# A fused attention and feed-forward layer: transposes, mask and bias moved off TensorE

### What does this kernel compute?

```python
xn = layernorm(x)                                  # x: (16, 4096, 1024), float32
x = x + attention(xn) + feed_forward(xn)

# attention: 8 heads of 64, windows of 128 rows, each looks at the window before, itself and the one after
xn = xn * ln_g + ln_b
qk, v = split(xn @ w_qkv.T)                        # queries and keys share one projection
bq = rotate(qk * 64 ** -0.5) ; bk = rotate(look_around(qk)) / scale
sim = einsum('bwie,bwje->bwij', bq, bk)            # 128 x 384 per window and head
sim = where(farther than 128 positions, or outside the sequence, NEG, sim)
out = softmax(sim) @ look_around(v)
attention = out @ w_out.T                          # 512 -> 1024

# feed forward: activations in 8-bit steps per row, weights in {-1, 0, 1} times a mean
h = silu(act_quant(xn) @ quant(w_gate).T) * (act_quant(xn) @ quant(w_up).T)   # 1024 -> 4096
feed_forward = act_quant(h) @ quant(w_down).T                                  # 4096 -> 1024
```

### What does the change do?

The exponentials and the attention result are transposed by DMA (eight and two transfers a tile) and no longer by TensorE with copies by ScalarE. The score matmuls no longer add a mask; VectorE adds it in PSUM ahead of the row maximum. The projection's bias is no longer a matmul; VectorE adds it as it takes the projection out of PSUM, and ScalarE makes only the swapped halves. The two PSUM banks that the transposes had become score banks, four in all. The scores of heads 0 to 3 now lie in the gate/up phase, those of 4 to 7 in the first four of twelve steps of the down phase, the values in the last eight. The moments of tile t + 2 move from the down phase to chunk 6 of the gate/up phase, its scale's refinement to chunk 0 of the next. One buffer of rows serves both transposes of the normalised tile.

```diff
-        exp_sb = [sb(f"exp{i}", [128, 384], BF16) for i in range(3)]
-        expT = [sb(f"expT{i}", [128, 384], BF16) for i in range(2)]
+        exp_sb = [sb(f"exp{i}", [128, 384], BF16) for i in range(4)]
+        expT = [sb(f"expT{i}", [128, 384], BF16) for i in range(4)]
...
-        pS = [st.enter_context(nc.psum_tensor(f"pS{i}", [128, 512], F32)) for i in range(2)]
-        pT = [st.enter_context(nc.psum_tensor(f"pT{i}", [128, 1024], BF16)) for i in range(2)]
+        pS = [st.enter_context(nc.psum_tensor(f"pS{i}", [128, 512], F32)) for i in range(4)]
...
+
+            def turn_exp(tp, h):
+                i = 8 * tp + h
+                cs = windows(tp)
+                span = slice(cs[0] * 128, (cs[-1] + 1) * 128)
+                e.wait_ge(Sx, i + 1)
+                if i >= 4:
+                    e.wait_ge(Tav, i - 3)
+                e.dma_start_transpose(out=blocks(expT[h % 4][:, span]),
+                                      in_=exp_sb[h % 4][:, span]).then_inc(LdE[h % 4], 16)
+
+            def turn_attn(tp, half):
+                part = slice(half * 256, (half + 1) * 256)
+                e.wait_ge(Vatt, 2 * tp + half + 1)
+                if tp:
+                    e.wait_ge(Tout, tp)
+                e.dma_start_transpose(out=blocks(attnT[:, part]), in_=attn_tm[:, part]).then_inc(LdA[half], 16)
...
                     e.dma_start(out=xr[t % 2][:], in_=x_in[rows(t), :]).then_inc(LdR[t % 2], 16)
+                if 1 <= t <= NT:
+                    for h in range(NH):
+                        turn_exp(t - 1, h)
+                        if h == 6:
+                            turn_attn(t - 1, 0)
...
-                        e.wait_ge(Sqk, t)
+                        e.wait_ge(Vqk, t)
                 elif t:
-                    e.wait_ge(Sv, t)
+                    e.wait_ge(Vv, t)
                 cols = slice(half * 512, (half + 1) * 512)
                 for k in range(8):
-                    e.matmul(out=pS[half][:], lhsT=xn2T[:, k * 128:(k + 1) * 128],
-                             rhs=wqkv_sb[:, k, cols], start=(k == 0), stop=False)
-                mm = e.matmul(out=pS[half][:], lhsT=onesrowb[:], rhs=beff[0:1, cols],
-                              start=False, stop=True)
+                    mm = e.matmul(out=pS[half][:], lhsT=xn2T[:, k * 128:(k + 1) * 128],
+                                  rhs=wqkv_sb[:, k, cols], start=(k == 0), stop=(k == 7))
                 mm.then_inc(Tv if half else Tqk, 1)
 
...
                     e.wait_ge(Vrot, tp + 2 if 2 in cs else tp + 1)
                     if tp + 1 < NT:
-                        e.wait_ge(Sqk, tp + 2)
-                elif h == 1:
-                    if tp + 1 < NT:
-                        e.wait_ge(Sv, tp + 2)
-                else:
-                    e.wait_ge(Sx, 8 * tp + h - 1)
-                out = pS[h % 2]
+                        e.wait_ge(Vqk, tp + 2)
+                elif h == 1 and tp + 1 < NT:
+                    e.wait_ge(Vv, tp + 2)
+                elif h >= 4:
+                    e.wait_ge(Sx, 8 * tp + h - 3)
+                elif tp:
+                    e.wait_ge(Sx, 8 * (tp - 1) + h + 5)
                 for c in cs:
-                    mm = e.matmul(out=out[:, c * 128:(c + 1) * 128],
+                    mm = e.matmul(out=pS[h % 4][:, c * 128:(c + 1) * 128],
                                   lhsT=qrot[tp % 2][c][:, h * 128:(h + 1) * 128],
                                   rhs=krot[(tp + c - 1) % 3][:, h * 128:(h + 1) * 128],
-                                  start=True, stop=(c == 1))
-                    if c == 0:
-                        mm = e.matmul(out=out[:, 0:128], lhsT=ident[:], rhs=tabs["mask0"][:],
-                                      start=False, stop=True)
-                    if c == 2:
-                        mm = e.matmul(out=out[:, 256:384], lhsT=ident[:], rhs=tabs["mask2"][:],
-                                      start=False, stop=True)
...
             def values(tp, h):
                 cs = windows(tp)
-                e.wait_ge(Se, 8 * tp + h + 1)
+                i = 8 * tp + h
+                e.wait_ge(LdE[h % 4], 16 * (i // 4 + 1))
                 if h == 0 and 2 in cs:
-                    e.wait_ge(Sv, tp + 2)
...
-                e.wait_ge(Sat, tp + 1)
                 for nb in range(2):
                     for k in range(4):
+                        if nb == 0 and k % 2 == 0:
+                            e.wait_ge(LdA[k // 2], 16 * (tp + 1))
                         mm = e.matmul(out=bank(nb), lhsT=attnT[:, k * 128:(k + 1) * 128],
...
             project(0, 0)
             project(0, 1)
-            shares = [0, 7, 14, 21, 28, 34, 40, 46, 52, 58, 64]
+
...
             for t in range(NT + 1):
...
                 for n in range(8):
                     if t < NT:
                         gate(t, n)
-                    if n == 7 and tp >= 0:
-                        scores(tp, 0)
+                    if n >= 4 and tp >= 0:
+                        scores(tp, n - 4)
                     if t < NT:
                         up(t, n)
                 if tp >= 0:
-                    for s in range(10):
-                        if s <= 6:
-                            scores(tp, s + 1)
+                    for s in range(12):
                         down(tp, shares[s], shares[s + 1])
-                        if 1 <= s <= 8:
-                            turn_exp(tp, s - 1)
-                        if s >= 2:
-                            values(tp, s - 2)
+                        if s < 4:
+                            scores(tp, s + 4)
+                        if s >= 4:
+                            values(tp, s - 4)
                 if t + 1 < NT:
                     project(t + 1, 0)
-                if tp >= 0:
-                    turn_attn(tp)
-                if t + 1 < NT:
...
-                    e.wait_ge(Te, i - 2)
-                e.activation(out=exp_sb[i % 3][:, lo:hi], in_=pS[h % 2][:, lo:hi], func=AF.Exp,
-                             bias=nmax[i % 3][:], scale=1.0).then_inc(Sx, 1)
-
-            def move_exp(tp, h):
...
-                src = next_bank()
-                e.wait_ge(Tat, tp + 1)
-                e.copy(out=attnT[:], in_=src[:, 0:512]).then_inc(Sat, 1)
+                if i >= 4:
+                    e.wait_ge(LdE[h % 4], 16 * (i // 4))
+                e.activation(out=exp_sb[h % 4][:, lo:hi], in_=pS[h % 4][:, lo:hi], func=AF.Exp,
...
                             decode_xq(t + 1)
                 if tp >= 0:
-                    soften(tp, 0)
-                    for h in range(1, NH):
+                    for h in range(NH):
                         soften(tp, h)
-                        move_exp(tp, h - 1)
-                        if h == 6 and t + 2 < NT:
-                            norm_scale(t + 2)
-                    move_exp(tp, NH - 1)
-                elif t + 2 < NT:
+                if t + 2 < NT:
                     norm_scale(t + 2)
                 if t + 1 < NT:
-                    move_qk(t + 1)
-                if tp >= 0:
-                    move_attn(tp)
...
                     op.then_inc(Vwa, 1)
-            e.tensor_copy(out=beff[:], in_=pF[0:1, 0:1024]).then_inc(Vbe, 1)
+            e.tensor_copy(out=bias[0:1, :], in_=pF[0:1, 0:1024]).then_inc(Vbe, 1)
+            e.wait_ge(Tbe, 9)
...
                 cs = windows(tp)
                 lo, hi = cs[0] * 128, (cs[-1] + 1) * 128
-                i = 8 * tp + h
-                e.wait_ge(Tsim, i + 1)
-                if i >= 3:
-                    e.wait_ge(Sx, i - 2)
-                e.tensor_reduce(out=nmax[i % 3][:], in_=pS[h % 2][:, lo:hi], axis=AX.X, op=OP.max,
+                out = pS[h % 4]
+                e.wait_ge(Tsim, 8 * tp + h + 1)
+
+                if cs == [0, 1]:
+                    chained(e.tensor_tensor(out=out[:, 0:128], in0=out[:, 0:128],
+                                            in1=mask[:, 0:128], op=OP.add))
+                elif cs == [1, 2]:
+                    chained(e.tensor_tensor(out=out[:, 256:384], in0=out[:, 256:384],
+                                            in1=mask[:, 128:256], op=OP.add))
+                elif len(cs) == 3:
+                    outer = out[:].rearrange("p (w n) -> p w n", n=128)[:, 0:3:2, :]
+                    chained(e.tensor_tensor(out=outer, in0=outer,
+                                            in1=mask[:].rearrange("p (w n) -> p w n", n=128),
+                                            op=OP.add))
+                settle()
+                e.tensor_reduce(out=nmax[:, h:h + 1], in_=out[:, lo:hi], axis=AX.X, op=OP.max,
                                 negate=True).then_inc(Vmax, 1)
 
             def weigh(tp, half):
...
+                if tp:
+                    e.wait_ge(LdA[half], 16 * tp)
...
                     op0=OP.mult, op1=OP.mult).then_inc(Vatt, 1)
+
+            def take_qk(t):
+                if t == 0:
+                    e.wait_ge(Vbe, 2)
+                else:
```

(145 more changed lines are left out.)

47 lines of the change are left out of this document (10 added, 37 removed).

### Where does the old version spend its time?

One profiled execution on the slowest core, in us unless ns is written; L12 is line 12 of the kernel. 1 busy time (PEld: TensorE's weight loads), 2 busy tenths in 40 slices (PEclk: granted clock), 3 DMA queues, 4 the chain that ended last, 5 costly groups with the idle time before them and its releaser, 6 DMA issues.

```text
span 3691.6 us, 60285 instructions; the slowest of 8 cores (3689.2 to 3691.6 us)
## 1 busy us (share of the span) xinstructions
PE 3348.7 (91%) x19756; PEld 1643.6 (45%) x19756; DVE 2231.3 (60%) x3901; ACT 1521.3 (41%) x2433; POOL 0.2 (0%) x4
## 2 busy tenths in 40 slices
PE   1002999999999999999999999999999999999998
PEld 0001444444454444444454444444454444444454
DVE  5998655655566555655565555655566555655563
ACT  0001444444444444444444444444444444444443
POOL 0000000000000000000000000000000000000000
PEclk6556999999999999999999999999999999999998
DMA  7773232333223232333333232333223332333221
GB/s 253 250 250 108 59 69 54 73 75 66 61 61 75 66 69 55 73 74 67 61 61 75 69 70 52 71 75 67 61 61 75 66 69 56 72 75 67 61 55 49
DMA packets 508945, 297.75 MB, mean 81 GB/s; under 512 B 474083, under 2 KB 474084, under 8 KB 505828
## 3 DMA queue, kind: packets, MB, share of 16 engines
q1 hardware_dynamic: 508644, 293.90, 34.0%
HBM read 142.85 MB, written 33.55 MB: 48 GB/s over the span
## 4 chain that ended last, share of the span: by engine, by line
PE 90%; DVE 5%; DMA 2%; issue 2%; ACT 0%; SPq 0%; DVEq 0%; ACTq 0%
PE pF L448 24%; PE pF L372 24%; PE pF L382 24%; PE pS L356 6%; PE pF L463 3%; PE pS L399 2%; PE pT L415 2%; DVE stage L654 2%; DVE stage L657 1%; DVE wsums L636 1%; DMA stage<-wgT 1%; PE pF L429 1%; PE pS L358 1%; PE pS L407 1%; PE pS L404 1%
## 5 line engine op out<-in xcount | busy, mean ns | idle before, releaser
L448 PE MATMUL pF<-wd,hqT 128*128 128x512 fp8e4 x4096 | 990.6, 380 | 6.1 <-DMA hqT<-hq_b 6.1
L372 PE MATMUL pF<-wg,xqT 128*128 128x512 fp8e4 x4096 | 969.1, 379 | 3.1 <-ACT gsb L585 3.1
L382 PE MATMUL pF<-wu,xqT 128*128 128x512 fp8e4 x4096 | 967.6, 379 | 0.0
L750 DVE SCALAR_TENSOR_TENSOR h_sb<-pF,xst,gsb 128x512 f32<-128x512 f32 x512 | 383.9, 750 | 512.4 <-PE pF L382 339.0
L585 ACT ACTIVATE gsb<-pF,xst 128x512 f32<-128x512 f32 x512 | 352.3, 688 | 822.7 <-PE pF L372 816.4
L372 PEld LDWEIGHTS pF<-wg,xqT 128*128 128x128 bf16 x4096 | 400.9, 98 | 487.5 <-issue 5.6
L382 PEld LDWEIGHTS pF<-wu,xqT 128*128 128x128 bf16 x4096 | 398.2, 98 | 468.6 <-issue 0.3
L448 PEld LDWEIGHTS pF<-wd,hqT 128*128 128x128 bf16 x4096 | 368.9, 98 | 340.3 <-issue 9.0
L563 ACT COPY expT<-pT 128x384 bf16<-128x384 bf16 (+1 forms) x512 | 242.3, 473 | 429.4 <-PE pF L429 377.5
L787 DVE TENSOR_REDUCE nmax<-pS 128x1 f32<-128x384 f32 (+1 forms) x512 | 278.2, 544 | 105.5 <-PE pS L407 88.6
L756 DVE TENSOR_REDUCE hst<-h_sb 128x1 f32<-128x512 f32 x512 | 340.9, 676 | 0.0
(11 more groups left out here) (76 smaller groups left out, 2484.9 us busy)
## 6 DMA issues: line engine op xcount, KB each, us to landing
xb<-x SPq DMA_DIRECT2D x64, 512.0 KB, 5.1
xr<-x SPq DMA_DIRECT2D x64, 512.0 KB, 5.0
y<-xr SPq DMA_DIRECT2D x64, 512.0 KB, 3.3
stage<-wgT SPq DMA_DIRECT2D x11, 2048.0 KB, 23.3
stage<-wuT SPq DMA_DIRECT2D x11, 2048.0 KB, 10.6
stage<-wdT SPq DMA_DIRECT2D x11, 2048.0 KB, 11.3
stage<-wqkvT SPq DMA_DIRECT2D x2, 2048.0 KB, 14.3
stage<-woutT SPq DMA_DIRECT2D x1, 2048.0 KB, 23.4
```

The costliest lines, as they stand in the source:

```text
L372: mm = e.matmul(out=bank(2 * n + 2), lhsT=xqT[t % 2][:, k * 128:(k + 1) * 128], rhs=wg_sb[:, k, n * 512:(n + 1) * 512], start=(k == 0), st ...
L382: mm = e.matmul(out=bank(2 * n + 3), lhsT=xqT[t % 2][:, k * 128:(k + 1) * 128], rhs=wu_sb[:, k, n * 512:(n + 1) * 512], start=(k == 0), st ...
L448: e.matmul(out=bank(nb), lhsT=hqT[:, k * 128:(k + 1) * 128], rhs=wd_sb[:, k, nb * 512:(nb + 1) * 512], start=(k == 0), stop=False)
L750: e.scalar_tensor_tensor(out=h_sb[:, n * 512:(n + 1) * 512], in0=bank(2 * n + 3), scalar=xst[t % 3][:, 26:27], in1=g_sb[n % 2][:], op0=OP. ...
```

### How fast was the old version?

| | before |
|---|---|
| time, median of 3 (lowest to highest) | 3692.45 us (3691.84 to 3775.46) |
| the profiled execution: time, span of the slowest core | 3693.49 us, 3691.6 us |
| TensorE matmul (PE) busy | 3348.7 us (91%) |
| VectorE (DVE) busy | 2231.3 us (60%) |
| ScalarE (ACT) busy | 1521.3 us (41%) |
| chain that ended last | PE 90%, DVE 5%, DMA 2%, issue 2% |
| DMA queue of the kernel, share of 16 engines | 34.0% |
| granted TensorE clock, mean over the span | 0.955 to 0.956 on all cores |

### What was predicted before the run?

The prediction took TensorE as the bound: 3692 us, less about 195 us of matmul work leaving it, plus 25 us of new waits, gives about 3522 us, range 3480 to 3610.

### Faster or slower?

The edit saved 5.1% of the run time.

The changed kernel takes 3503.92 us, median of 5 runs (lowest 3500.37), against 3692.45 us before: a ratio of 0.9486, 95% interval 0.9467 to 0.9504, or 188.5 us less.

What follows compares the result with a forecast made beforehand.

Steps and rivals of the forecast that it cites:

- That TensorE sets the time: Whole kernel: TensorE busy in nearly every slice, 90% of the chain of waits on it, no wait worth naming in steady part.
- That a matmul is worth its distance to the next start: TensorE: each matmul removed saves its pitch, not its listed mean; 0.06 us per transpose, 0.31 us per bias matmul.
- The sum of what leaves: TensorE: 2752 small matmuls at 0.055 to 0.06 us give 151 to 165 us, 128 bias matmuls 40; about 195 us.
- The charge of 25 us for new waits: End of each tile: the last attention half's transfer is exposed, 0.3 to 0.5 us per tile, 20 to 30 us in all.
- two microseconds of slack: Down phase: its order leaves the transposed exponentials about two microseconds; existing transposes land 3.2 us after issue and overlap.
- The way to the other side: DMA queue: ten transposes in turn at 3.2 us overfill a 16 us down phase; about 4550 us; slower by over 2%: 0.09.
- VectorE's extra work: VectorE, idle over 500 us, gets some 300 us; lags about one microsecond at the end of a gate/up phase, inside the slack.

### Why was the prediction right?

The main cause: TensorE was the bound before and stays it, and the change takes 2752 matmuls of 128 columns and 128 one-row bias matmuls off it. With as much matmul work put back on TensorE (the mask and bias matmuls themselves, and unread matmuls of the same size for the transposes) and VectorE's additions gone again, but the new order, the four score banks and the DMA transposes kept, the kernel took 3690.66 us, 0.9992 of the kernel before (interval 0.998 to 1.0004). With the work off TensorE, and the one wait that the new transfers bring removed by moving a single DMA issue, it took 3481.76 us. The difference, 209 us, is the gain of the work removed. Of it 22 us are given back to that wait, and the measured gain is 188.5 us; the 2 us by which this sum is off lie within the interval.

The forecast of 3522 us missed by 18 us: 14 us because more left TensorE than was counted, 3 us because the new waits were charged a little too high.

That TensorE sets the time. Held: in its steady part the trace before shows no wait of TensorE, and each part put back alone cost time at once: the mask matmuls 45.3 us, the bias matmuls 47.5 us, as many spare matmuls as there had been transposes 77 us. The rival, that the four score banks, the drawn-forward scores, the moved moments and ScalarE's lost copies earned part of the gain, is refuted as far as their sum goes: with all the matmul work back they leave 0.1%. Whether single ones of them help and others hurt by the same amount was not tried, nor how long the new transfers would have been waited for in the old order.

That a matmul is worth its distance to the next start, not its listed mean of 219 ns. Held for the small ones: three take 0.17 us in the timelines, 0.056 to 0.057 us each. A tile whose rows look at three windows is 51.99 us long with all the matmul work back, and 48.70 us without it and without waits: 3.29 us, which is 44 small matmuls (16 for the mask, 28 in the transposes' place) at 0.056 and two bias matmuls at 0.41. The Trainium skill ("TensorE: Matmul & The Clock Gate", section "Back-to-back issue gap") gives about 81 ns for a matmul of 128 columns in a stream where each brings its own weights, and 56 ns for one by itself. By its 81 ns the small ones would have been an estimated 223 us instead of the 151 to 165 us forecast. The traces decide for 56 to 57 ns, though every matmul here brings its weights; they have the small ones in short groups among larger ones.

The sum of what leaves, forecast at 195 us. It was 14 us too small, nearly all in one term: the bias matmul was priced at 0.31 us, from its start to the next one's, and costs 0.41 us. The matmul ahead of it loses some overlap as well: in the kernel before, eight projection matmuls and the step to the bias matmul take 1.82 us, where eight take 1.73 us without it:

```profile
2091.61 1.89 PE L356 MATMUL pS<-wqkv,xn2T 128*128 128x512 bf16 x8
2093.43 0.39 PE L358 MATMUL pS<-beff,onesrowb_s 1*128 1x512 bf16 x1
2096.12 1.90 PE L463 MATMUL pF<-wout,attnT 128*128 128x512 bf16 x8
```

Two times eight projection matmuls and a bias matmul, with four transposes once between, took 2091.61 to 2096.12, 4.51 us; the same sixteen without bias and transposes took 3.46 us. Less 0.24 us of transposes that is 0.81 us for two.

The charge of 25 us for new waits. The size came out right (22 us by moving one DMA issue, 23 us by leaving the exponentials untransposed), but for another place, and so by luck. The prediction charged the last half of the attention result; in the steady part TensorE waited 0.5 us for it in all. It gave the exponentials two microseconds of slack, from the landing time and the overlap of the existing transposes alone. What it left out is how long an issue holds its queue: a transpose of three blocks holds it 1.18 us, about as long as one of eight blocks (1.24 us), and the next starts 1.33 us after it. Ten of them nearly fill the 15 us of a down phase, the slack shrinks to nothing, and the eighth, queued behind half of the attention result, which is not needed until later and partly still waits for VectorE, comes late: TensorE loses 0.45 us in a tile that was followed start by start, 0.36 us a tile on the mean.

The way to the other side, ten small transfers one after another at 3.2 us each. They do follow one another, but mostly at 1.33 us, and land after 2.3 us. At the 3.2 us supposed, which was the landing time of larger ones, the phase would have overflowed; at 1.33 us it just does not. The Trainium skill ("VectorE: DVE Perf Modes", section "The three transpose paths") lists 390 ns for a 128 x 128 transpose by TensorE and 1309 ns by DMA, and its section "Rules for kernel authors" takes TensorE where the result may lie in PSUM and DMA otherwise. By single durations the change would lose. No run here times a DMA transpose of one such block; one of three blocks held the queue 1.18 us, but it ran beside TensorE, and the 56 ns on TensorE's stream were what counted.

VectorE's extra work. 300 us were forecast, 295 us came (2231 to 2526 us busy), and the lag at the end of a gate/up phase was expected to stay harmless. With the same work on VectorE and one DMA issue moved, no wait for exponentials is left, so it did; VectorE's 0.44 us a tile ahead of the attention result counted only because a transfer that was needed sooner stood behind it.

### What carries over to other kernels?

Where one engine's stream has no gaps, price what leaves it by the distance between starts, and include the neighbour that loses its overlap; put-back runs of single parts fall short of that price by the waits that they cover, so put everything back once as well. Count a DMA transpose twice, as a latency until it lands and as a time that it holds its in-order queue; the second fell only from 1.24 to 1.18 us between eight blocks and three, and many small ones fill a queue that a few large ones leave idle. In an in-order queue, order the transfers by when their results are needed: one that is needed later and still waits for another engine stood ahead of one whose data were ready, and moving that one line was worth 22 us.

### What did the runs show of the hardware that was not expected?

A DMA transpose of 128 x 384 held the issuing queue 1.18 us (median of 512 in the changed kernel; single ones up to 2.99 us), one of 128 x 1024 1.24 us, one of 128 x 2048 1.65 us, so the hold grows far less than the size. The landing time fell only from 3.2 us at 128 x 1024 to 2.3 us at 128 x 384. A matmul with a single row of weights and 512 columns cost 0.41 us in the stream, where one with 128 rows costs 0.216 us. When a matmul waited for a transfer, the matmul group behind it came late as well, by 0.14 us in a tile that was followed start by start. VectorE's in-place addition of a mask of 256 columns in PSUM took 424 ns, on banks beside those that TensorE was writing, and its group was idle for 0.3 us in all before it.
